# Causal attention inside one decoder kernel: six PSUM banks split four and two instead of three and three

## The chip, the cores and the metric

The kernel runs on one core of a Trainium2 chip. The metric is the device time of one launch in microseconds, as the median of several runs. Two kernels are compared by runs on the same chip.

## What is computed

Two decoder layers over x of 2 batches, 512 tokens and 128 channels. Each layer is self-attention, cross-attention and a feed-forward part, each added to x after a layer norm. Two of these parts are or contain the causal attention that this document is about, with 16 heads of 8 channels:

```python
attn = jnp.einsum('bhqd,bhkd->bhqk', q, k) * scale
attn = jnp.where(causal, -jnp.inf, attn)
attn = jax.nn.softmax(attn, axis=-1)
out = jnp.einsum('bhqk,bhkd->bhqd', attn, v)
```

The first is layer 0's self-attention (with an RMS norm and a rotation of q and k ahead of it), the second the attention inside layer 0's feed-forward part. The rest (cross-attention with a 154-token context, two mixtures of 8 experts, an attention made from a divergence) isn't touched.

## The kernel before

The engines each run an instruction list written out by hand, in order; they meet through semaphores alone. `causal_attention(s)` exists once per engine and is run twice, for s=0 and s=2. Each run is a loop over 16 groups g: a group is two heads (hh = 0, 1) of one batch. Two groups make a quad of four heads; in the text a group with odd g is odd, the others even.

Softmax is taken over keys, and the kernel needs the probabilities with keys on partitions (transposed) for the product with v. It subtracts each query's maximum, and for this the scores are computed twice:

- **Raw scores.** `raw_scores` makes, for query tile t (0 to 3) and both heads, a 128 x 128(t+1) block with queries on partitions (L402). A block is an *item*; a group has items 0 to 7, item i being tile i//2 of head i%2, so items 0 and 1 have 128 columns, 2 and 3 have 256, 4 and 5 have 384, 6 and 7 have 512. VectorE's `maximum` (L1368) adds the causal mask, takes the row maximum and reports `max_done`; in the trace it is one CUSTOM_DVE_ANT_0 and one DVE_READ_ACCUMULATOR2_ANT, and the report comes with the end of the latter. After item 7, L1375 and L1376 write the negated maxima into the q slots.
- **Transposed scores.** `turn_qm` (L388) transposes q with the maxima in it, ScalarE copies it out (L889), and `scores` (L413 and the mask matmuls L420) makes score minus maximum with keys on partitions, in three chunks c of two heads: m = 6g + 2c + hh. ScalarE's `exps` (L896) takes the exponential from PSUM into pT and reports `pT_ready`.
- `turn_qk` (L377) transposes q and k of group g+3, ScalarE copies them (L885). Both turns use bank 0.
- `values` (L438) multiplies pT with v for a whole quad, in bank 7, spread over the next even group; `turn_outputs` (L447) turns the result in the next odd group, after ScalarE has copied it (L901), and VectorE divides by the sums (L1282, L1285). After the first batch `turn_tokens` (L454) and `project_out` (L462) follow.

The order on TensorE is fixed. Group g has: scores c=0; the raw pair 6, 7 of group g+1; then `values` part 0 (even), `turn_outputs` (odd), or a context product (groups 0 and 1 of the first loop); scores c=1; raw pair 0, 1 of group g+2; `values` part 1 (even); `turn_qm`; scores c=2; raw pair 2, 3; `values` parts 2 and 3 (even); `turn_qk`; raw pair 4, 5. Ahead of the loop 14 items are made (LEAD), with filler matmuls (`keep_busy`, L285) between them; they are called the prologue.

Six banks hold the scores: 1, 2, 3 in turn the raw items, 4, 5, 6 in turn the transposed chunks. A raw item may be written when the item three before it has been reduced, a transposed chunk when the one three before it has been exponentiated.

Of the kernel before, what the change touches and what calls it, by code (L numbers as in the profile page):

```python
# [18 lines left out]
P = 128  # L19
NB = 2  # L20
NT = 4
TOK = NT * P
# [22 lines left out]
ACT = mybir.ActivationFunctionType  # L45
# [17 lines left out]
def decoder(nc, a, out):  # L63

    with ExitStack() as ctx:
# [10 lines left out]
        bank = [ctx.enter_context(nc.psum_tensor(f"bank{i}", [P, 512], FP)) for i in range(8)]  # L76
# [4 lines left out]
        causal = con[:, C_CAUSAL:C_CAUSAL + TOK]  # L81
        ident_bf = sb("ident_bf", [P, P], BF)
        halves = sb("halves", [P, 4, P], BF)
# [58 lines left out]
        qkT = sb("qkT", [P, 4, 2 * TOK], BF)  # L142
# [3 lines left out]
        pT = sb("pT", [P, 3, 2, 5 * TOK // 2])  # L146
# [132 lines left out]
        def _(pe):  # L279
# [58 lines left out]
            def causal_attention(s):  # L338

                n = 0 if s == 0 else 1  # L340
# [51 lines left out]
                def raw_scores(first, count):  # L392

                    for n_item in range(first, min(first + count, 8 * NG), 2):
                        g, i = divmod(n_item, 8)
                        t = i // 2
                        pe.wait_ge(S("qk_turned"), g + 1)
                        for hh in range(2):
                            if n_item + hh >= 3:
                                pe.wait_ge(S("max_done"), n_item + hh - 2)  # L400
                            r = slice(SLOT * hh, SLOT * hh + SLOT)
                            mm(bank[1 + (n_item + hh) % 3][:, 0:(t + 1) * P], qkT[r, g % 4, t * P:t * P + P],  # L402
                               qkT[r, g % 4, TOK:TOK + (t + 1) * P], start=True, stop=True).then_inc(S("raw_full"), 1)

                def scores(g, c):

                    for n, (j, at) in enumerate(CHUNKS[c]):
                        for hh in range(2):
                            m = 6 * g + 2 * c + hh
                            if n == 0 and m >= 3:  # L410
                                pe.wait_ge(S("pT_ready"), m - 2)
                            r = slice(SLOT * hh, SLOT * hh + SLOT)
                            mm(bank[4 + m % 3][:, at:at + (NT - j) * P],  # L413
                               qkT[r, g % 4, TOK + j * P:TOK + j * P + P], qmT[r, g % 2, j * P:TOK],
                               start=True, stop=False)
                        for a in range(2):
                            for hh in range(2):
                                m = 6 * g + 2 * c + hh
                                r = slice(SLOT * hh, SLOT * hh + SLOT)
                                last = mm(bank[4 + m % 3][:, at:at + P], halves[r, a, :], halves[r, 2 + a, :],  # L420
                                          start=False, stop=(a == 1))
                                if n == len(CHUNKS[c]) - 1 and a == 1:
                                    last.then_inc(S("scores_full"), 1)
# [360 lines left out]
        def _(act):  # L784
# [82 lines left out]
            def causal_attention(s):  # L867
                S = lambda name: sem(f"a{s}_{name}")
                for b in range(NB):
                    copy_zT(s, b, z_bank[b])  # L870
                    if s == 0 and b == 0:
                        layer_norm()
                    copy_qkv(s, b)
                if s == 0:
                    for part in range(3):
                        context(part)
                first_parts(s)
                second_parts(s)
                if s == 0:
                    context(3)  # L880

                def copy_qkT(g):

                    act.wait_ge(S("qk_full"), g + 1)
                    nc.scalar.copy(qkT[:, g % 4, :], bank[0][:].bitcast(BF)).then_inc(S("qk_turned"), 1)  # L885

                def copy_qmT(g):
                    act.wait_ge(S("qm_full"), g + 1)
                    nc.scalar.copy(qmT[:, g % 2, :], bank[0][:].bitcast(BF)[:, 0:TOK]).then_inc(S("qm_turned"), 1)  # L889

                def exps(g, c):
                    at, w = TOK * c, TOK if c < 2 else TOK // 2
                    for hh in range(2):
                        m = 6 * g + 2 * c + hh
                        act.wait_ge(S("scores_full"), m + 1)
                        af(pT[:, g % 3, hh, at:at + w], bank[4 + m % 3][:, 0:w], ACT.Exp)\  # L896
                            .then_inc(S("pT_ready"), 1)

                def copy_quad(quad):
                    act.wait_ge(S("o_full"), quad + 1)  # L900
                    nc.scalar.copy(o_quad[:], bank[7][:]).then_inc(S("quad_ready"), 1)  # L901

                def copy_oT(b):
                    act.wait_ge(S("oT_full"), b + 1)
                    nc.scalar.copy(oT[:, :], bank[7][:]).then_inc(S("oT_ready"), 1)

                copy_qkT(0)
                copy_qkT(1)
                copy_qkT(2)
                if s == 0:  # L910
                    inverse_rms(s, 1)
                copy_qmT(0)
                for g in range(NG):
                    if g >= 3:
                        act.wait_ge(S("o_full"), (g - 3) // 2 + 1)
                    if g % 2 and g > 1:
                        copy_quad(g // 2 - 1)
                    exps(g, 0)
                    if s == 0 and g < 2:
                        context(4 + 2 * g)  # L920
                    if g == NP + 2:
                        copy_oT(0)
                    exps(g, 1)
                    if s == 0 and g == 0:
                        context(5)
                    if g == NG - 1:
                        layer_norm()
                    if g + 1 < NG:
                        copy_qmT(g + 1)
                    exps(g, 2)  # L930
                    if g + 3 < NG:
                        copy_qkT(g + 3)
                copy_quad(NB * NQ - 1)
                copy_oT(1)
# [267 lines left out]
        def _(dve):  # L1202
# [152 lines left out]
            def causal_attention(s):  # L1355
                S = lambda name: sem(f"a{s}_{name}")
                prepare(s)

                def maximum(n_item):

                    g, i = divmod(n_item, 8)
                    b, u = divmod(g, NP)
                    dve.wait_ge(S("raw_full"), n_item + 1)
                    hh, t = i % 2, i // 2
                    w = (t + 1) * P
                    if n_item >= 2:
                        dve.wait_ge(S("max_done"), n_item - 1)
                    v.tensor_tensor_reduce(s_scr[:, i % 2, 0:w], bank[1 + n_item % 3][:, 0:w], causal[:, TOK - w:TOK],  # L1368
                                           1.0, LOWEST, ALU.add, ALU.max, top[:, g % 2, t, hh:hh + 1])\
                        .then_inc(S("max_done"), 1)  # L1370
                    if i < 7:
                        return
                    dve.wait_ge(S("max_done"), 8 * (g + 1))
                    q_t = qs_b[b].rearrange("p (t h) c -> p t h c", t=NT)[:, :, 2 * u:2 * u + 2, :]
                    link(v.tensor_scalar(q_t[:, :, :, TERM * HD], top[:, g % 2], -1.0, None, ALU.mult))  # L1375
                    v.scalar_tensor_tensor(q_t[:, :, :, TERM * HD + 1], top[:, g % 2], -1.0,  # L1376
                                           q_t[:, :, :, TERM * HD], ALU.mult, ALU.subtract)\
                        .then_inc(S("max_ready"), 1)

                for n_item in range(LEAD):  # L1380
                    maximum(n_item)
                for g in range(NG):
                    at = LEAD + 8 * g
                    quad, odd = divmod(g, 2)
                    for n_item in range(at, min(at + 8, 8 * NG)):
                        if n_item == at + 2 and odd and quad:
                            outputs(s, quad - 1)
                        if n_item == at + 4 and g == NP + 2:
                            add_projected(s, 0)
                        maximum(n_item)  # L1390
                    if g == NG - 1:
                        outputs(s, quad - 1)
                        next_input(s + 1, 0)
                outputs(s, NB * NQ - 1)
                add_projected(s, 1)
                next_input(s + 1, 1)
# [287 lines left out]
```

## Time and profile before

| | us |
|---|---|
| median of 3 runs | 656.66 (656.51 to 656.91) |
| the profiled execution's own time | 657.23 |
| its span, first to last instruction | 655.4 |
| first causal loop with its prologue, raw item 0 to the last values | about 33 to 133 |
| second one | about 305 to 401 |

The profile gives for each engine the time in which an instruction ran. A matmul's end is modelled, and an engine that is busy most of the time may still do so in short waits. PE is TensorE's matmul, PEld its weight load, DVE is VectorE, ACT ScalarE. In the timeline an idle time in brackets is that of the engine just before the row's first instruction, with what ended it by the semaphores.

### The profile page before, as it was taken

The page shows a single profiled execution, that of the slowest core. Times are in us where ns is not written, and L with a number is a line of the kernel's source. Part 1 is how long each engine was busy: PE and PEld are TensorE (multiplying, and loading weights), DVE is VectorE, ACT ScalarE, POOL GpSimd, SP SyncE. Part 2 cuts the span into 40 slices and gives each one's busy share as a digit, 9 for nine tenths or more (in the row PEclk, how much of TensorE's full clock was granted, in tenths as well). Part 3 has the DMA queues.
Part 4 walks back from the last instruction along what each step waited for, and adds up shares of the span by engine and source line. Part 5 has one row for each costly group of instructions (what it writes and reads, how often), then busy time and mean ns, then how long its engine had stood idle before and what let it go on. Part 6 is the DMA issues. An engine that isn't in the chain of part 4 may idle for free. (4 is left out here: it accounts for less than half of the span.)

```text
span 655.4 us, 12368 instructions
## 1 busy us (share of the span) xinstructions
PE 591.2 (90%) x4342; PEld 350.1 (53%) x4359; DVE 348.4 (53%) x1579; ACT 367.6 (56%) x894; POOL 101.4 (15%) x195
## 2 busy tenths in 40 slices
PE   8888988889989999988889798999998899999996
PEld 4534444434446444644444444677656657776775
DVE  6677776646641465567777675655525261312112
ACT  3767786748761777123887683535292464434331
POOL 3276000006540455008000000000000000000000
PEclk9998999999999999999999999999999889999999
DMA  8500000000000000070000000000000000000000
GB/s 231 185 1 2 2 1 3 1 1 0 2 1 0 2 1 1 1 252 6 1 2 2 1 2 1 0 1 1 1 0 1 1 0 1 1 0 17 1 1 17
DMA packets 9550, 12.30 MB, mean 19 GB/s; under 512 B 2312, under 2 KB 7056, under 8 KB 9232
## 3 DMA queue, kind: packets, MB, share of 16 engines
q1 hardware_dynamic: 9488, 11.50, 5.8%
q8 instruction: 35, 0.57, 0.3%
q14 instruction: 27, 0.22, 0.1%
HBM read 10.97 MB, written 0.52 MB: 18 GB/s over the span
## 5 line engine op out<-in xcount | busy, mean ns | idle before, releaser
L1368 DVE CUSTOM_DVE_ANT_0 rest<-bank,con 128x128 bf16<-128x128 f32 (+3 forms) x256 | 112.5, 487 | 46.4 <-PE bank L402 41.7
L896 ACT ACTIVATE pT<-bank 128x512 f32<-128x512 f32 (+1 forms) x192 | 91.5, 534 | 20.5 <-PE bank L420 20.4
L1003 ACT ACTIVATE wide<-bank,cols 128x512 f32<-128x512 f32 x64 | 43.5, 687 | 49.0 <-PE bank L635 48.9
L285 PE MATMUL bank<-halves,ident_bf 128*128 128x512 bf16 x238 | 60.7, 389 | 4.6 <-ACT v L847 1.5
L1514 DVE SCALAR_TENSOR_TENSOR z<-bank,gate,z 128x128 f32<-128x128 f32 x64 | 18.0, 344 | 85.9 <-PE bank L645 85.9
L645 PEld LDWEIGHTS bank<-values_x,wide 128*128 128x128 f32 x512 | 59.5, 192 | 7.2 <-issue 6.9
L952 ACT ACTIVATE pT<-pT,xneg 128x154 f32<-128x154 f32 x128 | 53.0, 416 | 14.4 <-DVE xneg L1419 11.6
L645 PE MATMUL bank<-values_x,wide 128*128 128x128 f32 x512 | 59.6, 275 | 0.0
L635 PE MATMUL bank<-zT,early 128*128 128x512 f32 x128 | 57.9, 595 | 0.0
L402 PE MATMUL bank<-qkT 64*128 64x128 bf16 (+3 forms) x256 | 53.5, 303 | 4.4 <-DVE top L1368 0.7
L1419 DVE CUSTOM_DVE_ANT_0 pT<-bank,mask 128x154 f32<-128x154 f32 x128 | 35.1, 312 | 41.8 <-PE bank L545 41.8
L885 ACT COPY qkT<-bank 128x1024 bf16<-128x1024 bf16 x32 | 32.4, 1012 | 23.9 <-PE bank L377 22.5
L438 PE MATMUL bank<-pT,v 128*9 128x128 f32 (+3 forms) x512 | 42.3, 434 | 3.6 <-DVE x L1267 1.2
L413 PE MATMUL bank<-qmT,qkT 64*128 64x512 bf16 (+3 forms) x256 | 40.6, 304 | 1.8 <-ACT pT L896 1.7
L1193 POOL TENSOR_TENSOR o_quad<-pT,xrs 128x52 f32<-128x52 f32 x64 | 17.4, 273 | 149.4 <-DVE xrs L1427 149.3
L285 PEld LDWEIGHTS bank<-halves,ident_bf 128*128 128x128 bf16 x255 | 23.5, 100 | 30.5 <-issue 9.2
L545 PE MATMUL bank<-kTx,wide 64*128 64x154 f32 x256 | 38.5, 337 | 1.4 <-ACT wide L941 1.4
L1196 POOL TENSOR_TENSOR pT<-pT,xrs 128x256 f32<-128x256 f32 x64 | 39.2, 613 | 0.0
L545 PEld LDWEIGHTS bank<-kTx,wide 64*128 64x128 f32 x256 | 23.6, 185 | 27.0 <-DVE xneg L1419 13.9
L635 PEld LDWEIGHTS bank<-zT,early 128*128 128x128 f32 x128 | 23.2, 190 | 23.7 <-issue 23.4
L645 PEld LDWEIGHTS bank<-w_l,wide 128*128 128x128 f32 x256 | 30.9, 192 | 8.0 <-issue 6.7
L420 PE MATMUL bank<-halves 64*128 64x128 bf16 x512 | 34.2, 218 | 0.0
(259 smaller groups left out, 987.9 us busy)
## 6 DMA issues: line engine op xcount, KB each, us to landing
early<-in_we SPq DMA_DIRECT2D x1, 2048.0 KB, 8.7
w_l<-in_w SPq DMA_DIRECT2D x1, 1024.0 KB, 6.5
x<-in_x SPq DMA_DIRECT2D x2, 256.0 KB, 4.0
early<-in_xWk SPq DMA_DIRECT2D x1, 512.0 KB, 6.4
early<-in_xWv SPq DMA_DIRECT2D x1, 512.0 KB, 7.5
early<-in_xWq SPq DMA_DIRECT2D x1, 512.0 KB, 7.0
early<-in_xWo SPq DMA_DIRECT2D x1, 512.0 KB, 6.0
out_x<-x SPq DMA_DIRECT2D x2, 256.0 KB, 2.3
```

Source lines behind the costliest of these rows:

```text
L285: mm(o[:], ident_bf[:], halves[:].rearrange("p a n -> p (a n)"), start=True, stop=True)
L402: mm(bank[1 + (n_item + hh) % 3][:, 0:(t + 1) * P], qkT[r, g % 4, t * P:t * P + P], qkT[r, g % 4, TOK:TOK + (t + 1) * P], start=True, stop ...
L413: mm(bank[4 + m % 3][:, at:at + (NT - j) * P], qkT[r, g % 4, TOK + j * P:TOK + j * P + P], qmT[r, g % 2, j * P:TOK], start=True, stop=False)
L438: last = mm(bank[7][32 * i:32 * i + VW, j * P:TOK], v9[:, b, j, 4 * k + i, :], pT[:, g % 3, i % 2, PT_AT[j]:PT_AT[j] + w], start=(j == 0), ...
L545: last = mm(bank[2 * (g % 2) + hh][:, 0:CTX], qTx[r, c, t * P:t * P + P], kTx[r, b, c, :], start=True, stop=True)
L635: mm(bank[2 + m % 4][:], w1[n][:, f * P:f * P + P], zT[:, b, :], start=True, stop=True).then_inc(S("h_full"), 1)
L645: last = mm(bank[6 + g % 2][:, t * P:t * P + P], hT[:, (g * fc + c) % 8, t * P:t * P + P], w2[n][:, e * fc + c, :], start=(c == 0), stop=( ...
L896: af(pT[:, g % 3, hh, at:at + w], bank[4 + m % 3][:, 0:w], ACT.Exp)\
L952: last = af(xp[:, g % 4, hh, 0:CTX], xs[:, g % 2, hh, :], ACT.Exp, bias=xneg[:, g % 2, hh:hh + 1], scale=-1.0, accum_out=xsum[:, g % 4, hh ...
L1003: ins = af(hT[:, m % 8, :], bank[2 + m % 4][:], ACT.Silu, bias=be1[:, f:f + 1])
L1196: nc.gpsimd.tensor_tensor(p, p, xrs[:, g % 4, :].unsqueeze(2).to_broadcast([P, 2, P]), ALU.mult)\
L1368: v.tensor_tensor_reduce(s_scr[:, i % 2, 0:w], bank[1 + n_item % 3][:, 0:w], causal[:, TOK - w:TOK], 1.0, LOWEST, ALU.add, ALU.max, top[:, ...
```

## The change

The raw items take turns on two banks (1, 2) and the transposed chunks on four (3, 4, 5, 6). So a raw item waits for the item two before it instead of three, and a transposed chunk for the one four before it instead of three. Nothing else is changed: no instruction is added, dropped or moved.

```diff
                         for hh in range(2):
-                            if n_item + hh >= 3:
-                                pe.wait_ge(S("max_done"), n_item + hh - 2)
+                            if n_item + hh >= 2:
+                                pe.wait_ge(S("max_done"), n_item + hh - 1)
                             r = slice(SLOT * hh, SLOT * hh + SLOT)
-                            mm(bank[1 + (n_item + hh) % 3][:, 0:(t + 1) * P], qkT[r, g % 4, t * P:t * P + P],
+                            mm(bank[1 + (n_item + hh) % 2][:, 0:(t + 1) * P], qkT[r, g % 4, t * P:t * P + P],
...
-                            if n == 0 and m >= 3:
-                                pe.wait_ge(S("pT_ready"), m - 2)
+                            if n == 0 and m >= 4:
+                                pe.wait_ge(S("pT_ready"), m - 3)
                             r = slice(SLOT * hh, SLOT * hh + SLOT)
-                            mm(bank[4 + m % 3][:, at:at + (NT - j) * P],
+                            mm(bank[3 + m % 4][:, at:at + (NT - j) * P],
...
-                        af(pT[:, g % 3, hh, at:at + w], bank[4 + m % 3][:, 0:w], ACT.Exp)\
+                        af(pT[:, g % 3, hh, at:at + w], bank[3 + m % 4][:, 0:w], ACT.Exp)\
...
-                    v.tensor_tensor_reduce(s_scr[:, i % 2, 0:w], bank[1 + n_item % 3][:, 0:w], causal[:, TOK - w:TOK],
+                    v.tensor_tensor_reduce(s_scr[:, i % 2, 0:w], bank[1 + n_item % 2][:, 0:w], causal[:, TOK - w:TOK],
```

## Rows read from the trace of the kernel before

**Rows 1.** The page, part 1: busy us, share of the span, instructions.

```profile
PE 591.2 (90%) x4342; PEld 350.1 (53%) x4359; DVE 348.4 (53%) x1579; ACT 367.6 (56%) x894; POOL 101.4 (15%) x195
```

**Rows 2.** Stretches (from:to, length; engines' busy us; clock): second loop, one quad.

```profile
304.90:403.10 98.20, 83.98 (x1017) 41.92 (x1020) 69.72 (x323) 71.32 (x139) 3.92 (x5) 1.00 0.01 2
331.40:342.30 10.90, 9.66 (x126) 4.80 (x127) 8.14 (x38) 8.85 (x17) 0.00 (x0) 1.00 0.01 2
```

**Rows 3.** Line L402, raw scores: what its idle engine waited for (us, times).

```profile
  DVE top L1368: 15.4, 37
```

**Rows 4.** Line L413, transposed scores, matmul and weight load: the same.

```profile
  ACT pT L896: 18.2, 36
```

**Rows 5.** Groups by line, TensorE: L413's matmuls alone.

```profile
L413 PE MATMUL bank<-qmT,qkT 64*128 64x512 bf16 (+3 forms) x256 | 40.6, 304 | 1.8 <-ACT pT L896 1.7
```

**Rows 6.** Timeline of one even group: start, us, engine, line, operation [idle before].

```profile
331.42 1.01 ACT L885 COPY qkT<-bank 128x1024 bf16<-128x1024 bf16 x1
...
331.68 0.56 DVE L1368 CUSTOM_DVE_ANT_0 rest<-bank,con 128x384 bf16<-128x384 f32 x1 [0.51 <-PE bank L402]
331.81 0.88 PE L402 MATMUL bank<-qkT 64*128 64x512 bf16 x2
...
332.30 0.09 PEld L402 LDWEIGHTS bank<-qkT 64*128 64x128 bf16 x1 [0.45 <-DVE top L1368]
332.32 1.09 ACT L896 ACTIVATE pT<-bank 128x512 f32<-128x512 f32 x2
...
332.62 1.05 PE L438 MATMUL bank<-pT,v 128*9 128x512 f32 x8
332.64 0.08 DVE L1368 DVE_READ_ACCUMULATOR2_ANT top<- 128x1 f32 x1
...
333.60 0.10 PEld L413 LDWEIGHTS bank<-qmT,qkT 64*128 64x128 bf16 x2 [0.86 <-ACT pT L896]
...
334.25 1.08 ACT L896 ACTIVATE pT<-bank 128x512 f32<-128x512 f32 x2 [0.83 <-PE bank L420]
...
337.16 1.01 ACT L885 COPY qkT<-bank 128x1024 bf16<-128x1024 bf16 x1 [0.61 <-PE bank L377]
```

**Rows 7.** Timeline of the odd group ahead of it.

```profile
326.35 1.01 ACT L885 COPY qkT<-bank 128x1024 bf16<-128x1024 bf16 x1 [0.61 <-PE bank L377]
...
327.23 0.09 PEld L402 LDWEIGHTS bank<-qkT 64*128 64x128 bf16 x1 [0.45 <-DVE top L1368]
...
327.58 0.08 DVE L1368 DVE_READ_ACCUMULATOR2_ANT top<- 128x1 f32 x1
...
327.90 0.66 PE L447 MATMUL bank<-con,o_quad 128*128 128x128 f32 x4 [0.28 <-ACT o_quad L901]
...
329.14 1.08 ACT L896 ACTIVATE pT<-bank 128x512 f32<-128x512 f32 x2 [0.30 <-PE bank L420]
...
330.76 0.45 PE L377 MATMUL bank<-ident_bf,slots 128*128 128x128 bf16 x5 [0.42 <-ACT qmT L889]
```

**Rows 8.** First loop, group 0: the context product behind raw pair 6, 7.

```profile
40.30 1.12 PE L305 MATMUL bank<-early,ctxT 128*128 128x512 f32 x2
```

**Rows 9.** Second loop, group 10: the projection behind raw pair 6, 7.

```profile
366.55 1.13 PE L462 MATMUL bank<-w_proj,oT 128*128 128x128 f32 x8 [1.35 <-ACT oT L905]
```

**Rows 10.** Second loop, end of group 13: raw items 3, 4, 5 in one run.

```profile
387.84 1.01 PE L402 MATMUL bank<-qkT 64*128 64x256 bf16 x3
...
388.72 0.08 DVE L1368 DVE_READ_ACCUMULATOR2_ANT top<- 128x1 f32 x1
```

**Rows 11.** Second loop's prologue: the read of item 5, and turn_qk(2).

```profile
307.78 0.08 DVE L1368 DVE_READ_ACCUMULATOR2_ANT top<- 128x1 f32 x1
...
308.20 0.61 PE L377 MATMUL bank<-ident_bf,slots 128*128 128x128 bf16 x8
```

**Rows 12.** Stretches with a lower granted clock, columns as in rows 2.

```profile
518.24:528.48 10.24, 10.02 (x40) 7.58 (x40) 6.39 (x31) 0.86 (x3) 0.00 (x0) 0.50 0.01 2
...
56.56:63.38 6.82, 4.78 (x50) 2.80 (x50) 5.69 (x20) 4.77 (x9) 4.26 (x6) 0.81 0.00 0
```

More of the change, by code:

```diff
@@ L419, in scores @@
                                 r = slice(SLOT * hh, SLOT * hh + SLOT)
-                                last = mm(bank[4 + m % 3][:, at:at + P], halves[r, a, :], halves[r, 2 + a, :],
+                                last = mm(bank[3 + m % 4][:, at:at + P], halves[r, a, :], halves[r, 2 + a, :],
                                           start=False, stop=(a == 1))
```

## The prediction, made before the changed kernel was run

> **What bounds the kernel now.** I read the page first: TensorE is busy 90% of the span, VectorE 53%, ScalarE 56% [rows 1]. That is an average over stages, so I took the stretches next. In the second causal loop TensorE is busy 84.0 of 98.2 us, ScalarE 71.3, VectorE 69.7, and a quad has 9.66, 8.85 and 8.14 us of work in some 10.9 us [rows 2]. No engine is full. The loop is set by its order and by who waits for whom, and the quad repeats: the copies of q and k that open the odd group and close the even one lie at 326.35 and 337.16, so a quad takes 10.81 us [rows 6, 7].
>
> Which waits does the change touch? Two. TensorE's raw matmuls wait for VectorE's maxima: 15.4 us, 37 times [rows 3]. Its transposed scores wait for ScalarE's exponentials: 18.2 us, 36 times [rows 4]. The change lengthens the first kind and shortens the second, and by these two sums it looks about even. The second sum misleads. It counts the weight load as idle while the matmuls ahead of it still stream. Of L413's matmuls alone only 1.7 us is put down to the exponentials [rows 5]. The even group shows why: the load at 333.60 is said to have been idle 0.86 us until pT, but `values`, started at 332.62 with 1.05 us of matmuls, was on the array until then, and the exponential that chunk c=1 waits for is the first of the two that start at 332.32 and take 1.09 together: it had ended by about 332.9. So the 3-bank wait was over some 0.7 us before the array came free [rows 6].
>
> Now the path through one quad, as I follow it in rows 6 and 7. ScalarE copies q and k (326.35) and then the quad's outputs; `turn_outputs` waits for that (327.90, array idle 0.28); scores c=1 follow; ScalarE's second pair of exponentials starts at 329.14, idle 0.30; then its copy of qmT, which `turn_qk` waits for at 330.76 (idle 0.42). Then raw pair 4, 5; the maximum of item 4 (331.68, after 0.51 idle); and raw item 7, whose load at 332.30 waited for that maximum. From there TensorE's own stream sets the pace: `values` at 332.62 with no idle noted, scores c=1, more `values`, `turn_qm`, scores c=2, the rest of `values` and `turn_qk`, whose result ScalarE takes at 337.16 after 0.61 of idle. ScalarE stood idle 0.83 before the exponentials of this half. A delay of raw item 7 in an even group has no slack to disappear in.
>
> **The change, part by part.**
>
> *Four banks for the transposed chunks.* It saves only what the array truly waits for: 1.7 us in four places over both loops [rows 5]. All four lie where other work ends later: one in group 1 of each loop, where the next turn waits for the slots or for qmT, and one in each last group, where ScalarE's exponentials are held by a layer norm's variance. I take 0, with a bound of 1.7 us of gain. In a regular quad chunk c=1 can't move up, since TensorE's order keeps `values` or `turn_outputs` ahead of it.
>
> *Two banks for the raw items.* Raw item 6 now waits for item 4, and item 7 for item 5. In the even group item 4 was reduced at 332.25 (331.68 + 0.56, and the read's end) and the load of item 7 followed 0.05 later; `values` began 0.32 after that load. Now item 7 waits for the read at 332.64 + 0.08 = 332.73 (unrounded), its load comes at 332.78, and `values` at 333.10 instead of 332.62 [rows 6]: **+0.48 us**, all on the path. In the odd group the read is at 327.58 + 0.08 = 327.66, the load at 327.71, the next instruction at 328.03. There `turn_outputs` waited for a copy until 327.90 [rows 7], so only **+0.13 us** is new; the remaining 0.35 goes into the idle 0.28 and the gap around it. A quad costs +0.61 us.
>
> The other pairs: raw 1 waits for item 7 of the group before, raw 3 for item 1, raw 5 for item 3. In even groups `values` stands between and they are long reduced. In odd groups raw 3 comes some 0.3 us later, in front of a `turn_qk` that anyway waits 0.42 us for qmT [rows 7]. I take 0; if it showed fully, 0.3 us in each of 11 odd groups, 3.3 us. VectorE's own stream moves by only 0.08 us: raw 6 is written at 332.30 + 0.42 (raw 4 to its maximum took 0.37 with 384 columns; 512 take 0.05 more), so item 6 starts at 332.73 instead of 332.64.
>
> *Places that differ.* In group 10 the projection waits 1.35 us for oT [rows 9] and hides the wait: 0. At the end of group 13 there is no `turn_qk`, so raw 3, 4 and 5 come in one run; raw 5 must now wait for item 3, whose read ends at 388.80 [rows 10], itself later by 0.2, where it waited for item 2 (0.35 earlier). That moves item 4 by 0.35 and group 14's `values` by 0.83 in all, the 0.13 of group 13 included. In groups 0 and 1 of the first loop the context product directly follows raw 7, at 40.30 with no idle [rows 8]: 0.48 each. In groups 0 and 1 of the second loop nothing follows but chunk c=1, and the turns wait for VectorE: 0.08 each. The same holds for group 3 of the first loop.
>
> *Prologue.* Item 5's read ends at 307.86 [rows 11]. The items shift by 0.08 before it, raw 7 loads at 307.99, two fillers of 0.22 follow its 0.22, and `turn_qk`(2) starts at 308.65 instead of 308.20. Part of that hides in the wait for the copy; items 8 to 13 then add a little. I take 0.52 per loop, between 0 (all hidden in fillers) and 0.8.
>
> *The sum.* Second loop: 0.52 + 2 x 0.08 + 0.48 (group 2) + 3 x 0.61 (groups 3 to 8) + 0.13 (9) + 0 (10) + 0.61 (11, 12) + 0.83 (13, 14) = 4.6. First loop: 0.52 + 3 x 0.48 + (0.08 + 0.48) + 2 x 0.61 + 0.13 + 0.61 + 0.83 = 5.3. Together **+9.9 us**. Behind each loop the stages follow one another, and their weights have long landed, so it reaches the end. Against the profiled execution's 657.23 that gives 667.1; the median of the runs lies 0.57 lower: **666.5 us**, +1.5%.
>
> *Bounds.* If the instruction behind a late raw 7 needs only the 0.22 us of streaming and not 0.32, 25 places lose 0.1 each (2.5 us), and a free prologue takes another 1.0, a real gain of the four banks 1.7: 661.3. If raw 3 shows fully, +3.3, and the prologue costs 0.8 each, +0.6: 670.4.
>
> **Rivals.**
>
> 1. *Hidden; no change.* Two banks still alternate, so VectorE reads one while TensorE writes the other. The Trainium skill says this in general (Perfetto Trace Analysis, "Matmuls": independent matmul groups should rotate through PSUM banks so that one group's evacuation overlaps the next group's matmuls); by that rule VectorE keeps its pace, and the time stays at 656.7. The trace agrees for VectorE, which I move by 0.08. It doesn't for TensorE: pair 6, 7 comes while items 4 and 5 are being reduced, and the instructions queued behind raw 7 have nothing to do with it. For this rival the 0.48 of the even groups would need slack between 332.62 and 337.16, and rows 6 show none. 6%.
>
> 2. *Faster.* If the 18.2 us of rows 4 are real, the four banks give them back and the raw banks take 9.9: 656.7 - 18.2 + 9.9 = 648.4. It decides from 9.9 us of true wait on. For it: ScalarE's idle 0.83 and 0.30 in front of the second pair. Against: rows 5, and `values` in front. 5%.
>
> 3. *The clock falls.* The granted clock is 1.00 (2.4 GHz) in the second loop [rows 2]. In the first it was at 0.81 over a group in which the array had long been idle, and that group took 6.82 us instead of the 5.74 of its like (331.42 to 337.16): +1.08 [rows 6, 12]. The new waits take TensorE's share of a quad from 9.66/10.81 = 89% to 85%. If that brings the clock to 1.2 GHz (0.50) twice more in each loop, +4.3 us: 670.8; in every quad, 16 x 1.08: 683.8. In a sentence of its own: the Trainium skill (TensorE: Matmul & The Clock Gate, "A second HAM failure mode: psum-queue depth-cycling") tells of a kernel in which short idles while it cycled through PSUM banks made the clock swing between its levels. Against: group 10 idles 1.35 and more in one place and the second loop still shows 1.00. 7%. The other way is possible too: the 10.24 us at 0.50 in the experts [rows 12] may move with the shift; they cost up to 5.1 us.
>
> **From this to the numbers.** Forecast, slower through raw 7, 662 to 671: 79%. A smaller loss, 658 to 662, with the bounds low together: 3%. Rivals 6, 5 and 7%. The range 662 to 671 leaves out the rivals and little else. Slower 0.89, same (within 0.2%, about what a measurement here tells from nothing) 0.06, faster 0.05.
>
> **What would show it.** In the changed profile the odd and even copies lie 11.42 us apart instead of 10.81. Raw items 6 and 7 are no longer 0.49 us apart across the maximum of item 4 alone: both loads wait for VectorE. L402's wait on the maxima rises from 15.4 us to some 28. `values` part 0 starts 1.42 us after the start of item 4's maximum instead of 0.94 (332.62 - 331.68). ScalarE's idle before the second pair goes from 0.83 to about 1.3 (even) and from 0.30 to about 0.43 (odd). L413's wait falls, and no time comes from it. I am wrong if chunk c=1 starts earlier than before in relation to the opening copy, if the even group isn't longer, or if the clock row differs.

## The result, and the profile after

| | before | after |
|---|---|---|
| median of 4 runs each, same chip, us | 656.59 (656.51 to 656.91) | 667.68 (667.05 to 674.05) |
| profiled execution, us | 657.23 | 667.51 |
| its span, us | 655.4 | 665.7 |

The changed kernel is slower: the ratio is 1.018 (95%: 1.0143 to 1.0216). The medians lie 11.1 us apart; 9.9 were forecast, 666.5 us within 662 to 671. The total came out close, but two of its parts were not as forecast, and they cancel in part. So the parts come first.

The profile's totals by engine and three groups by line (columns: busy us and mean ns, then idle time before and its releaser), to be read against [rows 1, 5]:

```profile
PE 597.3 (90%) x4342; PEld 351.3 (53%) x4359; DVE 353.9 (53%) x1579; ACT 367.6 (55%) x894; POOL 101.6 (15%) x195
...
L896 ACT ACTIVATE pT<-bank 128x512 f32<-128x512 f32 (+1 forms) x192 | 91.4, 533 | 31.1 <-PE bank L420 31.0
L402 PE MATMUL bank<-qkT 64*128 64x128 bf16 (+3 forms) x256 | 56.5, 307 | 15.3 <-DVE top L1368 13.3
...
L413 PE MATMUL bank<-qmT,qkT 64*128 64x512 bf16 (+3 forms) x256 | 39.2, 308 | 0.0
```

What the idle TensorE waited for, first L402 [rows 3], then L413 [rows 4]:

```profile
  DVE top L1368: 26.2, 76
```

```profile
  ACT pT L896: 10.6, 14
```

L402's wait on the maxima went from 37 places to 76, and its matmuls, not only its weight loads, now wait for them: 13.3 us, where it was 0.7. L413's wait fell by 7.6 us by the second row, and by 1.7 us by the matmuls' own. That fall brought no time, as the timeline of the even group shows. It is the same group, number 4 of the second loop, as in [rows 6]:

```profile
341.79 1.01 ACT L885 COPY qkT<-bank 128x1024 bf16<-128x1024 bf16 x1 [0.16 <-PE bank L377]
...
342.06 0.56 DVE L1368 CUSTOM_DVE_ANT_0 rest<-bank,con 128x384 bf16<-128x384 f32 x1 [0.39 <-PE bank L402]
...
342.77 0.77 PE L402 MATMUL bank<-qkT 64*128 64x512 bf16 x2 [0.38 <-DVE top L1368]
343.02 0.08 DVE L1368 DVE_READ_ACCUMULATOR2_ANT top<- 128x1 f32 x1
343.16 0.09 PEld L402 LDWEIGHTS bank<-qkT 64*128 64x128 bf16 x1 [0.32 <-DVE top L1368]
...
343.48 1.05 PE L438 MATMUL bank<-pT,v 128*9 128x512 f32 x8
...
344.45 0.10 PEld L413 LDWEIGHTS bank<-qmT,qkT 64*128 64x128 bf16 x2 [0.86 <-ACT pT L896]
...
345.11 1.08 ACT L896 ACTIVATE pT<-bank 128x512 f32<-128x512 f32 x2 [1.31 <-PE bank L420]
...
348.01 1.01 ACT L885 COPY qkT<-bank 128x1024 bf16<-128x1024 bf16 x1 [0.61 <-PE bank L377]
```

Item 5's read ends at 343.10, the load of item 7 follows at 343.16, and `values` begins at 343.48, 1.42 us after item 4's maximum began, where it was 0.94 before. ScalarE is then idle for 1.31 instead of 0.83. From copy to copy the group takes 6.22 us instead of 5.74. The load at 344.45 still carries 0.86 us of "wait for pT" with four banks, the same as with three: it is the time in which `values` streams.

The odd group ahead of it, the one of [rows 7]:

```profile
336.58 1.01 ACT L885 COPY qkT<-bank 128x1024 bf16<-128x1024 bf16 x1 [0.61 <-PE bank L377]
...
337.94 0.09 PEld L402 LDWEIGHTS bank<-qkT 64*128 64x128 bf16 x1 [0.32 <-DVE top L1368]
...
338.26 0.66 PE L447 MATMUL bank<-con,o_quad 128*128 128x128 f32 x4
...
339.50 1.09 ACT L896 ACTIVATE pT<-bank 128x512 f32<-128x512 f32 x2 [0.43 <-PE bank L420]
...
340.92 0.09 PEld L402 LDWEIGHTS bank<-qkT 64*128 64x128 bf16 x1 [0.30 <-DVE top L1368]
```

`turn_outputs` starts 1.68 us after the copy instead of 1.55, as forecast. The odd group takes 5.21 us instead of 5.07, and the quad 11.43 (336.58 to 348.01) instead of 10.81.

**Where the span's 10.27 us come from.** The copies of q and k (L885) lie at the same steps in both traces, so their distances can be subtracted. Here a loop goes from its first raw item to the last matmul of its projection (L462), some four us behind the last values. Forecasts are those of the prediction's sums.

| stretch | forecast | measured |
|---|---|---|
| start to the first raw item | 0 | -0.38 |
| loop 1: prologue and group 0 | 1.00 | 1.33 |
| groups 1 to 3 | 1.04 | 3.19 |
| groups 4 to 12 | 2.44 | 2.52 |
| end of group 12 to the last values | 0.83 | 1.09 |
| between the loops | 0 | 0.00 |
| loop 2: prologue, groups 0 and 1 | 0.68 | 2.01 |
| groups 2 to 12 | 3.05 | 3.31 |
| end of group 12 to the last values | 0.83 | 1.09 |
| behind loop 2 | 0 | -3.86 |

The loops cost 14.5 us, not 9.9. Behind the second one 3.9 us came back, with no part of the change in that stretch. Stretches of after, columns as in [rows 2]:

```profile
52.96:59.79 6.83, 6.72 (x48) 2.38 (x48) 4.47 (x18) 3.41 (x7) 6.60 (x9) 0.50 0.00 0
322.62:326.03 3.41, 3.19 (x29) 1.97 (x28) 1.75 (x10) 2.30 (x5) 0.00 (x0) 0.50 0.00 0
518.24:528.48 10.24, 7.67 (x40) 4.39 (x39) 3.54 (x18) 3.75 (x13) 0.00 (x0) 1.00 0.00 1
```

The last row of these is the stretch that had a granted clock of 0.50 in the kernel before [rows 12]. It is at 1.00 (2.4 GHz) now, and no such stretch of 10.24 us lies behind loop 2 in this trace. Everything behind loop 2 takes 246.88 us instead of 250.74. The first two rows are at 0.50 (1.2 GHz): 6.83 us in loop 1 where the group of before had 0.81 on the mean [rows 12], and 3.41 in groups 0 and 1 of loop 2, which had none [rows 2]. The 0.81 of before came from 3.41 us at 0.50, from 60.85 on.

**Groups 1 to 3 of loop 1** hold the largest miss. GpSimd works on q and k for the second half of that loop there. Timeline of group 1, after:

```profile
48.34 2.34 POOL L1146 TENSOR_TENSOR qk<-qk,rest 128x1024 f32<-128x1024 f32 x1
...
48.73 1.99 DVE L1375 TENSOR_SCALAR slots<-top 128x8 bf16<-128x8 f32 x1
...
50.76 1.08 DVE L1376 SCALAR_TENSOR_TENSOR slots<-top,slots 128x8 bf16<-128x8 f32 x1
...
51.89 0.40 PE L388 MATMUL bank<-ident_bf,slots 128*128 128x128 bf16 x4 [2.56 <-DVE slots L1376]
```

VectorE's two writes of maxima take 0.19 and 0.20 us when GpSimd is idle. Here the first began 0.39 us after GpSimd's addition and ended at 50.72, 0.04 us after that one ended (50.68). The second began at 50.76, just after GpSimd's next instruction, a cast of 1.04 us (50.75), and ended 0.05 us after it. The array stood idle for 2.56 us. In the kernel before the same writes came earlier, and the array waited 0.44 us for them:

```profile
47.62 0.45 DVE L1375 TENSOR_SCALAR slots<-top 128x8 bf16<-128x8 f32 x1
...
48.10 2.39 POOL L1146 TENSOR_TENSOR qk<-qk,rest 128x1024 f32<-128x1024 f32 x1
```

So a delay of one microsecond turned into a wait of two and a half. The kernel before has the same meeting two groups later, in group 3, where GpSimd's last subtractions run (58.64 to 60.91):

```profile
59.13 0.71 DVE L1375 TENSOR_SCALAR slots<-top 128x8 bf16<-128x8 f32 x1
59.87 1.08 DVE L1376 SCALAR_TENSOR_TENSOR slots<-top,slots 128x8 bf16<-128x8 f32 x1
...
61.01 0.61 PE L388 MATMUL bank<-ident_bf,slots 128*128 128x128 bf16 x4 [1.64 <-DVE slots L1376]
```

So the 3.19 us are three groups with different reasons. Group 1 takes 8.03 us instead of 5.77, with the wait of 2.56. Group 2 takes 8.29 instead of 5.74; 5.76 of its 8.29 us are at 0.50, while its writes take only 0.50 and 0.53. Group 3 takes 5.20 instead of 6.82, since neither the meeting nor the half clock is there any more.

The Trainium skill ("SBUF — State Buffer", section "Who interferes with whom") says that a VectorE instruction with two SBUF inputs and a GpSimd instruction that reads SBUF exclude each other, and that the later one stands until the first is over. The trace agrees for L1376, which has two such inputs: it took 1.08 us when it began behind the cast, and 0.20 in the kernel before, where it began with the addition (48.10) and the addition took 2.39 us instead of 2.34. L1375 has one SBUF input and was held in the same way; for what reason, no run here shows.

### The profile page after: what moved, and what is told of

Read it like the earlier page. It is cut to its first block and busy times, and to the rows that moved or that the text cites. A ratio compares the mean times of both kernels' runs of the same rounds, so it can differ in the third digit from the quotient of the medians.

```text
span 665.7 us, 12370 instructions
## 1 busy us (share of the span) xinstructions
PE 597.3 (90%) x4342; PEld 351.3 (53%) x4359; DVE 353.9 (53%) x1579; ACT 367.6 (55%) x894; POOL 101.6 (15%) x195
## 5 line engine op out<-in xcount | busy, mean ns | idle before, releaser
L1368 DVE CUSTOM_DVE_ANT_0 rest<-bank,con 128x128 bf16<-128x128 f32 (+3 forms) x256 | 115.6, 488 | 55.1 <-PE bank L402 48.3
L402 PE MATMUL bank<-qkT 64*128 64x128 bf16 (+3 forms) x256 | 56.5, 307 | 15.3 <-DVE top L1368 13.3
L285 PE MATMUL bank<-halves,ident_bf 128*128 128x512 bf16 x238 | 58.9, 380 | 4.4 <-ACT v L847 1.5
L885 ACT COPY qkT<-bank 128x1024 bf16<-128x1024 bf16 x32 | 32.4, 1012 | 26.1 <-PE bank L377 25.2
L402 PEld LDWEIGHTS bank<-qkT 64*128 64x128 bf16 x256 | 18.6, 94 | 40.9 <-issue 22.1
L413 PE MATMUL bank<-qmT,qkT 64*128 64x512 bf16 (+3 forms) x256 | 39.2, 308 | 0.0
```

What stands on the lines that cost most here:

```text
L285: mm(o[:], ident_bf[:], halves[:].rearrange("p a n -> p (a n)"), start=True, stop=True)
L402: mm(bank[1 + (n_item + hh) % 2][:, 0:(t + 1) * P], qkT[r, g % 4, t * P:t * P + P], qkT[r, g % 4, TOK:TOK + (t + 1) * P], start=True, stop ...
L413: mm(bank[3 + m % 4][:, at:at + (NT - j) * P], qkT[r, g % 4, TOK + j * P:TOK + j * P + P], qmT[r, g % 2, j * P:TOK], start=True, stop=False)
```

## Experiments

Theory A: the loss is the raw pair's wait for VectorE with two banks, in front of work that doesn't depend on it; the fourth transposed bank is worth nothing. Theory B: the fourth bank gives time and the raw side takes more than was counted. Theory F: loop 1's surplus is the meeting of VectorE's slot writes with GpSimd. Theory H: a shift alone moves the stretches at 0.50. Each ratio is to the kernel before, run again beside the experiment. In these 51 later runs the kernel before measured 654.0 to 662.0 us, a wider spread than in the first four; a difference under 2 us says little. The spread goes with the mean granted clock: 654.0 us at 0.993, 656.4 at 0.991, 662.0 at 0.981. Three of the changed kernel's four runs were at 0.991 too, with 667.05 to 667.86 us, so at the same mean clock the change costs about 11 us. In kernels with added lines the line numbers are up to three higher (L888 is L885).

**e1_raw2_sc3: the raw half of the change alone.** The raw items take turns on two banks, the transposed chunks keep their three, and bank 3 stays empty.

```diff
-                            if n_item + hh >= 3:
-                                pe.wait_ge(S("max_done"), n_item + hh - 2)
+                            if n_item + hh >= 2:
+                                pe.wait_ge(S("max_done"), n_item + hh - 1)
...
-                            mm(bank[1 + (n_item + hh) % 3][:, 0:(t + 1) * P], qkT[r, g % 4, t * P:t * P + P],
+                            mm(bank[1 + (n_item + hh) % 2][:, 0:(t + 1) * P], qkT[r, g % 4, t * P:t * P + P],
...
```

> Two banks for the raw scores, three for the transposed ones, the sixth bank left empty. Theory A (the whole loss is TensorE's wait for VectorE at raw items 6 and 7, and the fourth bank of the transposed scores brings nothing): the same time as the changed kernel, 667.7 us give or take 1, a quad of 11.42 us. Theory B (the fourth bank gives back a real part of the 18.2 us of waits on the exponentials, and the raw banks cost more than the total shows): slower than the changed kernel, by 5 to 18 us, a quad above 11.7 us.

Measured: 668.08 us, ratio 1.0176 (1.0112 to 1.0241).

```profile
336.26 1.01 ACT L885 COPY qkT<-bank 128x1024 bf16<-128x1024 bf16 x1 [0.61 <-PE bank L377]
...
341.47 1.01 ACT L885 COPY qkT<-bank 128x1024 bf16<-128x1024 bf16 x1 [0.16 <-PE bank L377]
...
344.79 1.08 ACT L896 ACTIVATE pT<-bank 128x512 f32<-128x512 f32 x2 [1.31 <-PE bank L420]
...
347.69 1.01 ACT L885 COPY qkT<-bank 128x1024 bf16<-128x1024 bf16 x1 [0.61 <-PE bank L377]
```

The quad is 11.43 us, as with four banks, and the loops take 111.92 and 106.13 us against 111.94 and 106.12. With two raw banks the fourth transposed bank is worth nothing to within 0.02 us a loop. B falls.

**e2_raw4_sc2: the opposite split.** Four banks for the raw items, two for the transposed chunks, the waits to match.

```diff
-                            mm(bank[1 + (n_item + hh) % 3][:, 0:(t + 1) * P], qkT[r, g % 4, t * P:t * P + P],
+                            mm(bank[1 + (n_item + hh) % 4][:, 0:(t + 1) * P], qkT[r, g % 4, t * P:t * P + P],
...
-                            mm(bank[4 + m % 3][:, at:at + (NT - j) * P],
+                            mm(bank[5 + m % 2][:, at:at + (NT - j) * P],
...
```

> The opposite split: four banks for the raw scores, two for the transposed ones. Theory A: raw item 7 no longer waits for item 4, so an even group can gain up to 0.3 us, but chunk c=1 now waits for both exponentials of chunk 0: in the odd group its second head goes from 328.5 to about 328.9 (+0.4), in the even group it takes back most of the gain. A quad of 10.9 to 11.3 us, in all 657 to 664 us. Theory B (waits on the exponentials are what binds): well above that, over 670 us.

Measured: 663.64 us, ratio 1.0089 (1.0045 to 1.0132). The median of its ten runs holds two of 671.9 and 672.3 us that the ratio leaves out; the other eight have a median of 662.1. The profiled execution was one of these two, with several stretches at 0.50, so only a quad is read from it in which the granted clock was 1.00 throughout:

```profile
332.08 1.01 ACT L885 COPY qkT<-bank 128x1024 bf16<-128x1024 bf16 x1 [0.70 <-PE bank L377]
...
335.88 0.28 PE L413 MATMUL bank<-qmT,qkT 64*128 64x256 bf16 x1 [0.26 <-ACT pT L896]
...
337.51 1.01 ACT L885 COPY qkT<-bank 128x1024 bf16<-128x1024 bf16 x1
...
343.17 1.01 ACT L885 COPY qkT<-bank 128x1024 bf16<-128x1024 bf16 x1 [0.66 <-PE bank L377]
```

The odd group takes 5.43 us (+0.36 over before) and the even one 5.66 (-0.08). The wait moved to the other side: chunk c=2 now stands for the exponentials (0.26 us, and 0.21 for its second head), in the odd group, where no `values` hides it. Three and three beats both other splits, and taking the third raw bank costs more than taking the third transposed one. A fourth raw bank brings the even group 0.08 us at most.

**e3_raw7_late: three and three, raw item 7 behind `values` part 0.** This asks whether the place of the waiting instruction decides. Even groups only; `raw_scores` gets an argument `heads` in place of `range(2)`.

```diff
-                    raw_scores(at, 2)
+                    late = new and not first
+                    raw_scores(at, 2, range(1) if late else range(2))
...
                     elif new:
                         values(quad - 1, (0,))
+                        raw_scores(at, 2, range(1, 2))
```

> Three and three banks as before, but in the even groups with values ahead of chunk c=1 (2, 4, 6, 8, 12, 14) raw item 7 is issued behind part 0 of values instead of ahead of it. Theory A (what is queued behind raw item 7 pays its wait): values starts at once behind item 6, chunk c=1 about 0.3 us earlier, 12 groups: 656.6 - 3.6 = 653.0 us, and item 7 is late for VectorE by 0.2 us, which the turn behind it hides. Theory C (the wait is cheap and VectorE's pace sets the loop): no gain or a loss, 656.6 us or more.

Measured: 655.76 us, ratio 0.996 (0.9932 to 0.9987). The median is of all 11 runs, one of which took 1136.33 us, for a reason that isn't known; without it the median is 655.25, and the ratio leaves it aside. That is 2.5 us under the kernel before beside it (657.74), where 3.6 were expected.

```profile
333.32 1.01 ACT L887 COPY qkT<-bank 128x1024 bf16<-128x1024 bf16 x1
...
334.02 1.05 PE L438 MATMUL bank<-pT,v 128*9 128x512 f32 x8
...
335.00 0.39 PE L402 MATMUL bank<-qkT 64*128 64x512 bf16 x1
...
338.83 1.01 ACT L887 COPY qkT<-bank 128x1024 bf16<-128x1024 bf16 x1 [0.61 <-PE bank L377]
```

`values` starts 0.70 us behind the copy instead of 1.20, and the even group takes 5.51 us instead of 5.74. So even with three banks the pair cost the array time in front of `values`. That is A's mechanism, seen from its other side.

**e5_strict67: three and three, but pair 6, 7 in the loop waits as if there were two banks.**

```diff
-                                pe.wait_ge(S("max_done"), n_item + hh - 2)
+                                pe.wait_ge(S("max_done"), n_item + hh - (1 if i == 6 and n_item >= 14 else 2))
```

> Three and three banks, but in the loop (not in the prologue) raw items 6 and 7 wait for items 4 and 5, as with two banks; every other wait is as before. Theory A: the regular quad is 11.42 us as in the changed kernel, and without the prologue's part and the one at the end of group 13 some 8.4 us are lost, 664 to 666 us. Rival D (the loss sits in the prologue and in the first groups, where the banks are short): about 658 us and a quad near 10.8 us.

Measured: 668.86 us, ratio 1.0167 (1.0119 to 1.0216), above its forecast. The quad is that of the changed kernel, 11.42 us, so the 0.61 us a quad are pair 6, 7 and nothing else. What belongs to other pairs is absent here: the prologue's distance stays at 3.05 us (3.69 in after), and group 9 takes 5.23 (5.45). The surplus over the forecast lies in loop 1, at 109.12 us with the slot write L1375 at 2.22 us, and in loop 2, at 106.99 with 10.24 us at 0.50 in its first groups.

**e6_quad_first: three and three, ScalarE copies the quad's outputs ahead of q and k.** This takes away what `turn_outputs` waits for [rows 7].

```diff
-                    if g % 2 and g > 1:
-                        copy_quad(g // 2 - 1)
...
+                    if g % 2 == 0 and g > 0:
+                        copy_quad(g // 2 - 1)
```

> Three and three banks; ScalarE copies a quad's outputs at the end of the even group, ahead of the copy of q and k, in the 0.61 us in which it was idle, instead of behind it. Theory A (the path of the odd group runs over these two copies): turn_outputs, which waited for the copy until 327.90, can follow raw item 7 at 327.55, so an odd group loses 0.35 us, 5.07 to about 4.7; 14 quads: 5 us less, about 652 us. Rival: the copy delays that of q and k by what ScalarE's idle time can't take, or VectorE's slots hold the turn: no change.

Measured: 655.80 us, ratio 0.9982 (0.9952 to 1.0013): a miss. In loop 2 the odd groups 3, 5, 7 and 11 each take about 0.30 us less (group 3: 4.77 instead of 5.07), but 9 stays at 5.07 and 13 gains nothing: fewer places than the forecast took. In loop 1 it is groups 5, 7 and 11. Loop 2 takes 98.47 us instead of 99.72, about four times 0.30.

**e7_both: e6 and e3 together, the late item 7 in odd groups too.**

```diff
-                    raw_scores(at, 2)
+                    late = (new and not first) or (odd and quad > 0)
+                    raw_scores(at, 2, range(1) if late else range(2))
...
                         turn_outputs(quad - 1)
+                        raw_scores(at, 2, range(1, 2))
```

> Three and three banks, the quad's copy first as above, and raw item 7 issued behind part 0 of values (even) and behind turn_outputs (odd). Theory A: 0.24 us less per even group as measured with raw item 7 late alone, 0.35 per odd one, or somewhat more since turn_outputs now needs neither: a quad of 10.1 to 10.3 us instead of 10.81, 648 to 651 us. Rival: VectorE gets item 7 later and its slots then bound both turns: a quad of 10.6 us or more.

Measured: 651.36 us (650.02 to 657.01), ratio 0.9922 (0.989 to 0.9954). It beats both kernels.

```profile
331.12 1.01 ACT L888 COPY qkT<-bank 128x1024 bf16<-128x1024 bf16 x1
...
336.62 1.01 ACT L888 COPY qkT<-bank 128x1024 bf16<-128x1024 bf16 x1
...
339.66 0.40 PE L388 MATMUL bank<-ident_bf,slots 128*128 128x128 bf16 x4 [0.81 <-DVE slots L1379]
...
341.47 1.01 ACT L888 COPY qkT<-bank 128x1024 bf16<-128x1024 bf16 x1 [0.22 <-PE bank L377]
```

The even group takes 5.50 us instead of 5.74 and this odd one, group 5, 4.85 instead of 5.14. In it the array now waits 0.81 us for VectorE's slots: item 7 has become the late one.

**e8_after_both: the edits of e7, the same lines, on the changed kernel.** If the place of raw 7 were all, they would win back most of the loss.

> The same two edits on top of the changed kernel (four and two banks). Raw item 7's wait is off TensorE's path, raw item 6's wait for item 4 stays ahead of values and turn_outputs. Theory A (any wait of TensorE's queue ahead of these costs what stands behind it): still slower than the same edits with three and three banks, by 0.5 to 0.9 us a quad, 7 to 13 us in all. Rival E (only item 7 counted): as fast as those, within 2 us.

Measured: 674.08 us, ratio 1.0246 (1.0199 to 1.0293), slower than the changed kernel itself and 22.7 us over e7, where 7 to 13 were expected.

```profile
358.95 0.39 PE L402 MATMUL bank<-qkT 64*128 64x512 bf16 x1
359.37 0.69 DVE L1371 CUSTOM_DVE_ANT_0 rest<-bank,con 128x512 bf16<-128x512 f32 x1 [0.59 <-PE bank L402]
...
359.99 0.09 DVE L1371 DVE_READ_ACCUMULATOR2_ANT top<- 128x1 f32 x1
...
360.13 0.23 PE L402 MATMUL bank<-qkT 64*128 64x128 bf16 x1 [0.35 <-DVE top L1371]
...
360.29 0.83 PE L438 MATMUL bank<-pT,v 128*9 128x384 f32 x8
```

Item 7 comes late behind `values`, VectorE is idle 0.59 us for it and reports at 360.08; item 1 of the next group may be written only then, since with two banks it shares item 7's, and `values` part 1 stands behind it. The even group takes 6.55 us. With two banks the wait can't be moved away, since the next pair meets it; a third bank is what lets item 7 be late.

**e9_after_pool_split: the changed kernel, GpSimd's addition L1146 in four quarters.**

```diff
-                    link(tt(both, both, scr, ALU.add))
+                    for i in range(4):
+                        some = slice(i * NT * H // 2, (i + 1) * NT * H // 2)
+                        ins = tt(both[:, some], both[:, some], scr[:, some], ALU.add)
+                    link(ins)
```

> The changed kernel with GpSimd's last addition of the rotation (2.34 us, second batch, first loop) in four instructions of a quarter each. In the changed kernel VectorE's small write of the slots in group 1 took 1.99 us instead of 0.19 and ended 0.04 us after that addition. Theory F (the write waits for the GpSimd instruction that runs): it takes under 0.8 us now, the group of 8.04 us loses 1.2 to 1.8 us, and the clock of that stretch may stay up: 664 to 667 us. Rival G (the write is slow for another reason, or what is saved is waited for elsewhere): group and time as in the changed kernel, 667.7 us.

Measured: 665.26 us (664.15 to 669.53), ratio 1.0128 (1.007 to 1.0185).

```profile
49.41 2.78 POOL L1148 TENSOR_TENSOR qk<-qk,rest 128x256 f32<-128x256 f32 x4
...
49.81 0.38 DVE L1378 TENSOR_SCALAR slots<-top 128x8 bf16<-128x8 f32 x1
50.22 0.66 DVE L1379 SCALAR_TENSOR_TENSOR slots<-top,slots 128x8 bf16<-128x8 f32 x1
...
50.93 0.40 PE L388 MATMUL bank<-ident_bf,slots 128*128 128x128 bf16 x4 [0.52 <-DVE slots L1379]
```

The writes of group 1 take 0.38 and 0.66 us instead of 1.99 and 1.08, each ending 0.05 us after the quarter beside it, the array waits 0.52 us instead of 2.56, and the group takes 6.25 us instead of 8.03. F holds there. Group 2 takes 6.87 us instead of 8.29, but not through F: its writes met the subtractions and took longer than before the edit, 0.77 and 1.09 us instead of 0.50 and 0.53. What is absent is the stretch at 0.50; groups 1 to 3 of this trace have none. Whether the long wait in group 1 had brought it about isn't shown. The median lies 2.4 us under that of the changed kernel, with overlapping ranges and not measured side by side, and the profiled execution, the longest of the four, had a new stretch at 0.50 in group 10 of both loops (11.8 us instead of 9.4). This trace also shows the start of loop 2 at full clock: 3.68, 7.40 and 4.94 us, where after has 3.69, 8.03 and 5.11 and before 3.06, 6.98 and 4.78. So of the 2.01 us there, 1.20 is the change and 0.8 the stretch at 0.50.

**e10_both_pool_split: the edit of e9 on e7.**

> Three and three banks with the quad's copy first and raw item 7 late, as in the fastest version so far (651.4 us), and GpSimd's last addition of the rotation in four parts. Theory F (VectorE's slot writes wait for the GpSimd instruction that runs): in that version the slot writes of the first loop took 0.88, 0.46, 0.94 and 1.09 us; only the second lies beside that addition, the others beside casts and subtractions that stay as they are, so little is to be had, 0 to 0.5 us: 651 us. Rival: the shifted GpSimd work meets the writes elsewhere, up to 1.5 us either way.

Measured: 652.67 us (649.10 to 658.29), ratio 0.9941 (0.9901 to 0.9981). No gain over e7 can be told: in that kernel the writes don't meet the long addition. The write of 0.46 us that the expectation puts beside it ended at 48.28, as the addition began (48.32).

**e4_shift: the kernel before with 64 more filler matmuls ahead of loop 2.** Theory H: if the shift alone moves the stretches at 0.50, the part behind loop 2 changes though nothing in it did.

```diff
-                keep_busy(12 if s == 0 else 32, bank[4])
+                keep_busy(12 if s == 0 else 96, bank[4])
```

> The kernel before with 64 more filler matmuls of 0.216 us ahead of the second loop, 13.8 us of busy TensorE and nothing else. Theory H (where the clock falls depends on where the program's quiet places come to lie in time, so a pure shift can move or remove such a stretch): some of the stretches at 0.50 appear, vanish or change length behind the fillers; the experts' part behind the second loop takes 246.9 us instead of 250.7, in all 666 to 671 us. Rival I (a stretch at 0.50 follows from what the program does there): the same 10.24 us in the same place of the program, 670.5 us.

Measured: 670.51 us, ratio 1.0191 (1.0156 to 1.0227).

```profile
59.80:66.60 6.80, 6.14 (x42) 2.46 (x44) 4.97 (x21) 3.38 (x7) 0.56 (x1) 0.50 0.00 0
100.70:107.50 6.80, 5.60 (x50) 1.76 (x48) 1.89 (x9) 2.28 (x5) 0.00 (x0) 0.50 0.01 2
```

The 10.24 us stretch was gone and the part behind loop 2 took 246.84 us, as in after. But these two stretches at 0.50 lie ahead of the fillers, where the code is that of the kernel before, and there the first trace had one of 3.4 us, and none near group 10. So they differ between executions of the same code too, and whether the shift had a part in it stays open. What is shown is the price: in the twelve traces the part behind loop 2 takes 250.7 us with the long stretch (four of them) and 246.8 or 246.9 without, 3.9 us for 10.24 at half clock.

## Why the prediction was right, and where it was not

**The wait of item 7: right.** Forecast 0.48 and 0.13 us, and 0.61 a quad; measured 0.48, 0.14 and 0.61 (e1 the same, e5 by pair 6, 7 alone). `values` began 1.42 us after item 4's maximum, as written.

**Four transposed banks worth nothing: right,** shown by e1. The reading that the 18.2 us of weight-load wait [rows 4] were mostly streaming time [rows 5] held: the same load carries the same 0.86 us with a bank more.

**Group 10 at 0: right,** 9.38 us in both traces.

**VectorE's own shift: too small.** I put item 6 only 0.08 us later, from the write of item 6. In after it is 0.17: item 6's matmul starts 0.14 us after item 4's read has ended (342.77), and not 0.05. That, and raw pairs meeting two-bank waits where items come in one run, make the start of loop 2 cost 1.20 us at full clock against 0.68 forecast, and the end of a loop 1.09 against 0.83. In the run at the end of group 13 VectorE itself stood idle for items, 0.24 us before item 2 and 0.16 before item 4. So the first rival's sentence that the trace agrees for VectorE doesn't hold there: with two banks it too loses its pace.

**Raw item 3 at 0: right in the regular quad, wrong in group 9.** Its wait is there in the odd groups (340.92, 0.30), and the old wait for qmT hides it. In group 9 another turn stands ahead of `turn_qk`; the group grew by 0.38 us and not by 0.13. e5, where item 3 doesn't wait, shows 0.16.

**Places without values: missed.** The sum took a later slot write as harmless in groups 1 to 3 of loop 1. They cost 3.19 us against 1.04. In group 1 the slot writes slid behind GpSimd's addition, which e9 shows; group 2 ran at half clock, for a reason that isn't shown; group 3 lost the meeting that it had had. [rows 12] had shown that group 3 was disturbed, and I asked only after its clock, not after GpSimd, whose 4.26 us stand in the same row. I also compared its 6.82 us with 5.74, the time of an even group. Its like is an odd one, 5.07 [rows 6, 7], and of the 1.75 us between them the slots explain most: the array waited 1.64 us for them in that group, and 0.23 in the odd group of [rows 7], at 329.39. So the 1.08 us that the third rival takes for the price of the clock measured something else. By e9 3.41 us at 0.50 cost 0.8 us at the start of loop 2, and 6.83 us cost 2.4 in group 10.

**The clock: the rival came true in part, in both directions.** There were 3.4 us more at 0.50 in each loop, which cost 0.8 us in the second, by e9. The 10.24 us behind them were gone for -3.86, where I had bounded this at 5.1. In the regular quads the clock stayed at 1.00; the quad of after, columns as in [rows 2]:

```profile
336.58:348.01 11.43, 10.22 (x126) 5.08 (x126) 8.51 (x38) 8.86 (x17) 0.00 (x0) 1.00 0.01 2
```

The records give the array 10.22 of 11.43 us, 89% as before, where I had put 85% from an unchanged 9.66: the modelled busy time grew with the waits. The Trainium skill ("TensorE: Matmul & The Clock Gate", "A second HAM failure mode: psum-queue depth-cycling") tells of swings of the clock from short idles between PSUM banks; the trace doesn't show it in the quads, whose 11.43 us are the 10.81 of before plus the 0.61 of waits.

So the direction and the largest term rest on the mechanism named, and the closeness of the total in part doesn't. The 14.5 us of the loops hold 6.8 us more at 0.50 and a meeting with GpSimd that the sum left out, and 3.9 us came back behind them that another execution might not have given. At the same mean clock the loss is about 11 us, against 9.9 forecast. Three kernels that carry the wait of pair 6, 7 (this one, e1 and e5) have medians of 667.7, 668.1 and 668.9 us, so the loss itself is repeated.

## What to carry to other kernels

A bank count is how far an in-order producer may run ahead. Price one bank less by what stands behind the waiting instruction, not by the reader's pace, and take the true wait from the matmul rows, since a weight load's idle time counts the streaming of what is ahead of it. If the waiting instruction is in front of independent work, move it behind that work and keep the bank that lets it be late (e3, e7); with a bank too few the move makes it worse (e8). A delay in a place that seems free should be followed to the engine that works beside it.

## What the hardware showed beside that

- Two VectorE writes of 128x8 elements, 0.19 and 0.20 us alone, took 1.99 us beside a GpSimd addition of 2.34 us and 1.08 us beside the cast behind it. In quarters the addition took 2.78 us and the writes 0.38 and 0.66.
- It is so in all twelve traces. 43 of the first writes (L1375 here, one SBUF input) began during a GpSimd instruction. They took 0.20 to 2.22 us, and each ended 0.04 or 0.05 us after the end of a GpSimd instruction. The other 341 took 0.18 or 0.19. Of the second writes (L1376, two SBUF inputs) 17 began during one and took 0.53 to 1.09 us, ending 0.04 or 0.05 us after it; the others took 0.19 or 0.20.
- Stretches with a granted clock of 0.50 came and went between executions, also where the code is the same: 3.41 to 10.24 us long, and the longest cost 3.9 us in the experts. Over 51 runs of one kernel the mean granted clock was 0.981 to 0.993 and the time 662.0 to 654.0 us.
